# A graph attention layer on one core: the context tiles start 128 bytes behind a multiple of 256 bytes, in place of 192

**Trace summary.** One profiled execution on the slowest core, in us unless ns is written; L12 is line 12 of the kernel. 1 busy time (PEld: TensorE's weight loads), 2 busy tenths in 40 slices (PEclk: granted clock), 3 DMA queues, 4 the chain that ended last, 5 costly groups with the idle time before them and its releaser, 6 DMA issues.

```text
span 1106.4 us, 26079 instructions
## 1 busy us (share of the span) xinstructions
PE 1072.1 (97%) x8082; PEld 1068.0 (97%) x8082; DVE 990.6 (90%) x3287; ACT 987.0 (89%) x2885; POOL 849.9 (77%) x1027
## 2 busy tenths in 40 slices
PE   3899999999999999999999999999999999999996
PEld 3799999999999999999999999999999999999996
DVE  5789999999999999999999999999999999999987
ACT  3689999999999999999999999999999999999985
POOL 2478778778778778778778778778778778788775
PEclk9999999999999999999999999999999999999999
DMA  9155556655546555556555556555556555556442
GB/s 194 54 153 162 172 160 173 181 169 166 170 158 185 167 171 164 164 166 176 174 174 163 168 163 182 167 174 163 167 164 180 168 174 163 167 164 175 145 144 101
DMA packets 216827, 180.99 MB, mean 164 GB/s; under 512 B 101616, under 2 KB 200560, under 8 KB 216688
## 3 DMA queue, kind: packets, MB, share of 16 engines
q1 hardware_dynamic: 215344, 179.12, 55.5%
q10 hardware_dynamic: 1344, 0.20, 0.2%
HBM read 104.53 MB, written 74.71 MB: 162 GB/s over the span
## 4 chain that ended last, share of the span: by engine, by line
PE 95%; POOL 1%; issue 1%; ACT 1%; SPq 1%; DVE 1%; DMA 0%; POOLq 0%; ACTq 0%
PE b_ps L721 10%; PE b_ps L722 10%; PE b_ps L723 10%; PE ac_ps L721 8%; PE ac_ps L723 8%; PE ac_ps L722 8%; PE o_ps L723 6%; PE o_ps L722 6%; PE o_ps L721 6%; PE pc_ps L721 4%; PE pc_ps L722 4%; PE pc_ps L723 4%; PE sc_ps L721 4%; PE sc_ps L723 4%; PE sc_ps L722 4%
## 5 line engine op out<-in xcount | busy, mean ns | idle before, releaser
L348 POOL TENSOR_TENSOR probs<-probs,prob_inv 128x768 f32<-128x768 f32 x128 | 188.5, 1472 | 163.6 <-DVE prob_inv L618 163.6
L409 ACT ACTIVATE probs<-neg_scores,neg_max 128x128 f32<-128x128 f32 x768 | 299.6, 392 | 4.5 <-DVE neg_max L562 2.8
L325 POOL TENSOR_TENSOR pt_lo<-pt,pt_hi 128x768 fp32r<-128x768 f32 x126 | 233.0, 1849 | 12.8 <-ACT pt_hi L402 3.0
L562 DVE CUSTOM_DVE_ANT_0 neg_scores<-sc_ps,edge_bias 128x128 f32<-128x128 f32 x768 | 191.2, 286 | 27.5 <-PE sc_ps L723 21.3
L309 POOL TENSOR_TENSOR xt_lo<-xt,xt_hi 128x384 fp32r<-128x384 f32 x128 | 132.7, 1037 | 24.8 <-ACT xt_hi L396 24.8
L409 ACT ACTIVATION_READ_ACCUMULATOR probs<-neg_scores,neg_max 128x1 f32 x768 | 144.5, 188 | 0.0
L606 DVE TENSOR_TENSOR ctx_lo<-pc_ps,ctx_hi 64x384 fp32r<-64x384 f32 x250 | 138.3, 553 | 4.6 <-ACT ctx_hi L438 1.0
L595 DVE SCALAR_TENSOR_TENSOR k_lo<-ac_ps,bk_col,k_hi 64x256 fp32r<-64x256 f32 x256 | 123.3, 482 | 20.4 <-ACT k_hi L427 18.4
L320 POOL TENSOR_TENSOR x_bf<-x_in,out_bias 128x384 f32<-128x384 f32 x128 | 132.2, 1032 | 1.9 <-DVE resid L542 1.3
L427 ACT ACTIVATE k_hi<-ac_ps,bk_col 64x256 fp32r<-64x256 f32 x256 | 120.5, 471 | 12.7 <-PE ac_ps L723 3.7
L721 PE MATMUL b_ps<-wv_hi,xt_hi 128*128 128x384 f32 x384 | 128.8, 335 | 0.0
(11 more groups left out here) (104 smaller groups left out, 3927.5 us busy)
## 6 DMA issues: line engine op xcount, KB each, us to landing
moved<-turned SPq DMA_DIRECT2D x126, 384.0 KB, 2.6
pt<-moved SPq DMA_DIRECT2D x504, 96.0 KB, 2.2
x_quad<-in_x_dram SPq DMA_DIRECT2D x128, 192.0 KB, 3.8
x_in<-in_x_dram SPq DMA_DIRECT2D x128, 192.0 KB, 2.5
out_dram<-normed SPq DMA_DIRECT2D x128, 192.0 KB, 2.3
adj_in<-in_adj_dram SPq DMA_DIRECT2D x128, 16.0 KB, 2.2
stage_q<-in_L_gnn_Wq_dram SPq DMA_DIRECT2D x4, 144.0 KB, 3.3
stage_k<-in_L_gnn_Wk_dram SPq DMA_DIRECT2D x4, 144.0 KB, 4.9
```

Source lines behind the costliest of these rows:

```text
L325: nc.gpsimd.tensor_tensor(pt_lo[:, r, :].rearrange("k (h a j) -> k h a j", h=HEADS, a=QUADS), pt[:, at, :].rearrange("k (a h j) -> k h a j ...
L348: nc.gpsimd.tensor_tensor(p, p, r, ALU.mult).then_inc(probs_done, 1)
L409: last = nc.scalar.activation(probs[:, s.half(0), cols], neg_scores[:, cols], ACT.Exp, scale=-1.0, bias=neg_max[:, s.half(0), h:h + 1], ac ...
L562: last = nc.vector.tensor_tensor_reduce(out=neg_scores[:, cols], in0=sc_ps[:, cols], in1=edge_bias[:, s.half(0), :], scale=-1.0, scalar=FL ...
```

**Timings so far.**

| | before |
|---|---|
| median of three runs | 1108.38 us (1107.99 to 1109.37) |
| the profiled execution's own time | 1108.2 us |
| its span | 1106.4 us |
| granted TensorE clock | 1.0 of full speed |
| busy shares, VectorE, ScalarE, GpSimd | 90%, 89%, 77% |
| mean share of the 16 DMA engines by queue q1 | 55.5% |
| `o_ps` matmuls on the page, three groups | 375 each, mean 334 to 335 ns |
| ScalarE's write of `ctx_hi`, 64x384 | 250 of 473 ns |
| VectorE's write of `ctx_lo`, 64x384 | 250 of 553 ns |

**Task.**

```python
q, k, v = heads(x @ Wq + bq), heads(x @ Wk + bk), heads(x @ Wv + bv)
scores = einsum('bhqd,bhkd->bhqk', q, k) / sqrt(64)
probs = softmax(scores + where(adj, 0.0, -9e15), axis=-1)
ctx = einsum('bhqk,bhkd->bhqd', probs, v)      # the context: [graph, 128 tokens, 384]
out = layernorm(x + ctx @ Wf + bf)
```

**Modification.** An unused tile of 48 float32 values per partition (192 bytes) is reserved ahead of `ctx_hi`, and one of 16 values (64 bytes) behind `ctx_lo`. The two context tiles move by 192 bytes, which puts them 128 bytes behind a multiple of 256 bytes where they were 192 behind one. All that lies behind them moves by 256 bytes. No instruction, wait or size is altered.

```diff
         pt_hi = sb("pt_hi", [TOK, 2, HEADS * TOK], F32R)
         pt_lo = sb("pt_lo", [TOK, 2, HEADS * TOK], F32R)
+
+        sb("space_before_ctx", [128, 48])
         ctx_hi = sb("ctx_hi", [128, CH, TOK], F32R)
         ctx_lo = sb("ctx_lo", [128, CH, TOK], F32R)
+        sb("space_behind_ctx", [128, 16])
         resid = sb("resid", [TOK, 2, HID])
```

**Estimate beforehand.** The prediction took TensorE as the bound, busy for 97% of the span. A projection at the pace of ac_ps would save 4.9 us (1103.5 us); expecting under half, about 2 us, it forecast 1106.5 us, range 1101 to 1111.5.

**Outcome.** Faster: a run takes 0.71% less time than it did.

The change makes the kernel faster: 1100.17 us (median of four, 1099.58 to 1100.83) beside 1108.18 us for the kernel before, a ratio of 0.9929 with a 95% interval of 0.9917 to 0.9940. That is 8.0 us, or 0.7%. The profiled execution took 1099.58 us with a span of 1097.8 us, at a granted TensorE clock of 0.999 of full speed.

A forecast was written before the change was run, and what follows sets the result against it.

The forecast's parts named there:

- The direction: Whole kernel: faster by over 0.2% at a chance of 0.40, within 0.2% at 0.38, slower by over 0.2% at 0.22.
- the product from which the gain was to come: The projection: at the pace of ac_ps its matmuls would take 169.4 ns in place of 174, 4.3 ns less each.
- The bound: TensorE bounds the kernel, busy for 97% of the span, with 95% of the chain of waits; context writes have slack.
- case for a slower kernel: Projection: collisions with other engines' accesses slow it to 176.3 ns, 2.5 ns more per matmul, 1111.3 us; slower had chance 0.22.
- The halving: Projection: something under half of 4.9 us, about 2 us, as only the stationary operand moves and the streamed one stays.
- the full gain: Projection at the pace of ac_ps: 4.3 ns less in each of 1125 matmuls, 4.9 us, which gives 1103.5 us.

**Why the prediction was wrong.**

The forecast was 1106.5 us with a range of 1101 to 1111.5; the time is 1100.17 us. The size was four times too small (1.9 us forecast from 1108.4, 8.0 measured), and the range ended 0.8 us too high. The direction was the likeliest one named, and it was right by luck: the product from which the gain was to come gained nothing.

**The main cause.** Of the 8.0 us, 7.6 come from matmuls whose operands did not move. In each slot the nine matmuls of the context product and the nine of queries or keys behind it follow the projection. Before the change they started 117.6 ns apart; after it the first four still do and the others are 113.3 ns apart. So 1060.0 + 1057.5 ns became 1036.7 + 1020.0 ns, 60.8 ns less a slot, or 7.6 us over 125 slots. The projection itself, which reads the moved tiles, went from 1562.5 to 1564.2 ns. What counts of the move is the start address within 256 bytes, 192 before and 128 after: with the tiles moved by a full 256 bytes the kernel took 1108.55 us and its slot stayed at 8307 ns.

The slow pace is a state that is carried over into these products from what ran ahead of them. Three measurements show it. In the kernel before, the one context product that follows the scores in place of a projection ran at 113 ns a matmul, beside 117.8 behind a projection, and the queries and keys in `ac_ps`, which take 113 ns in every steady slot, took 117 once while the pipeline filled. With the context tiles moved by a full 256 bytes, the run's first context product and what follows it, which start behind a pause of TensorE, settled at 113.6 ns, and at 117.9 in a slot behind a projection; in the kernel before that same first stretch stayed at 117 ns, so behind a pause either pace may follow. And with every tile in its place of before and one short matmul put between projection and context, the later matmuls settled at 113.3 ns, though the kernel became slower, 1116.34 us, as that entry made the context stage 98 ns longer.

**The bound was read rightly.** The prediction held that TensorE bounds the kernel and that the writes of the context have slack: TensorE's busy time fell by 8.2 us and the time by 8.0, while the write of `ctx_hi` stayed at 473 ns (472 after) and that of `ctx_lo` at 553.

**The step that failed.** The prediction took the pace of a product as fixed by the places of that product's own operands, and so counted only the projection's 1125 matmuls, at most 4.3 ns each. They gave nothing (0.2 ns more each). The nine context matmuls at 117.5 ns stood in its rows, beside others of the same size at 113 ns, and the prediction used them only as the price of its case for a slower kernel. With the nine behind them they were the reserve: 18 x 125 x 4.3 ns is 9.7 us, of which the change took 7.6. The trace of before could have told: the queries and keys run at 117 ns into `b_ps` and at 113 ns into `ac_ps` with the same tiles as operands (the nine into `b_ps` took 602.57 - 601.51 = 1.06 us), so operand places could not be the whole reason.

**The halving.** The forecast took under half of the full gain, as only the stationary operand (the context, which is loaded into the array) moves and the streamed weights do not. No row bore on that share. Moving the stationary operand alone gave the 7.6 us. With both tiles at a multiple of 256 bytes (at 0) it gave too: the projection lost 28 ns a slot and the stretch behind it gained 57.

**The case for a slower kernel** had the projection fall to 176.3 ns a matmul by a collision with other engines' accesses. That did not happen with both tiles at 128. A projection about that slow does occur at 0 (1590.8 ns for nine, 176.8 each) and in part when only one tile is at 128 (176.0 with the high part alone, 174.5 with the low part alone). That other engines have to do with it no run shows, and the faster stretch behind outweighs it each time: 1104.87, 1104.37 and 1102.08 us, all below 1108.

**Two read ports.** The Trainium skill, "TensorE: Matmul & The Clock Gate", section "Step-by-step: what each phase is for", says that weight loads and the streamed operand have read ports of their own, so that a load takes no read bandwidth from the running matmul. It says nothing of start addresses. Whoever concludes from it that the place of the loaded tiles can't touch the pace isn't borne out here: with those tiles moved from 192 to 0 within 256 bytes the projection went from 173.6 to 176.8 ns a matmul, and the change as a whole has a ratio of 0.9929.

**What stays open.** Why this state of loads and matmuls exists, why the context at 192 hands over the lasting slow one, with the streamed weights at 192 and at 0 alike, and what decides between the two behind a pause. The last weight load alone doesn't decide it (with the low tile alone at 128 the last load was at 192 and the stretch was fast), nor the distance of the two operands alone (with the weights moved by 64 bytes, in place of the context, the stretch stayed slow and the time was 1106.92 us). Which part of the chip holds the state no run shows.

**What to carry to other kernels.**

Where TensorE is the bound and its matmuls stand back to back, list the distance between starts for each product, and compare products of the same shape. If the same shape, or even the same operands, runs at two paces, the slower stretch is a reserve, and its cause may lie in the product ahead of it. Compare steady slots, not the fill or the run-out: behind a pause of TensorE this kernel shows either pace. Start addresses of stationary tiles within 256 bytes are then worth trying one at a time, high and low parts together, and each trial has to be summed over the product itself and those behind it, since one can pay for the other.

**What the runs showed of the hardware.**

- A stretch of weight loads and matmuls of 256 float32r columns has two lasting paces, 113.3 and 117.6 ns, at the same granted clock of 1.0, with the same operands. In the steady slots of the kernel before it held the slow one over 18 matmuls and left it when the scores began; after the change it left it after four. While the pipeline of the kernel before filled, the slow one once held through queries, scores and `ac_ps`, from 53.71 to 57.83 us.
- A matmul of 64 columns ahead of a product that uses the same weights costs more than its columns: from its start to the start of the second full matmul went 604.20 - 603.97 = 0.23 us, and the context stage grew by 98 ns.
- With the stationary blocks of a product taken in turn from tiles at two residues (start addresses within 256 bytes, 128 and 192), its 384-column matmuls took 174.5 to 176.0 ns on average, 173.6 to 173.8 with both at 192 or both at 128, and 176.8 with both at 0.
- Near the end of the work, in the kernel with the high part alone at 128, the granted clock was 0.95 over 3.5 us in which TensorE was busy for 1.28 us, and 0.59 over the next 3.7 us, between its two levels of 1.2 and 2.4 GHz; matmuls of 384 columns started 0.32 us apart there for a while. The kernel before, busy for 1.28 of 3.5 us in the same place, kept 1.00, and its matmuls started 0.17 us apart.
